# A register load on VectorE split in two, and the third stage's one-hot matrices made by VectorE instead of ScalarE

**Profile.** The page is one execution under the profiler, slowest core; times in us unless marked ns, Lnnn a source line. Parts: engine busy times, 40 slices in busy tenths (PEclk is TensorE's granted clock), DMA queues, the critical chain, the costliest instruction groups (busy, mean ns, idle before and its releaser), DMA issues.

```text
span 7920.9 us, 128626 instructions
## 1 busy us (share of the span) xinstructions
PE 5270.3 (67%) x22602; PEld 3729.4 (47%) x22602; DVE 4214.5 (53%) x11705; ACT 2184.2 (28%) x4501; POOL 5008.0 (63%) x5181
## 2 busy tenths in 40 slices
PE   6999356565000566667999999999766666566565
PEld 3444233333000334335888888888534343333343
DVE  7700366565000455555666666666555555566665
ACT  3445011111000000002655555555311111133332
POOL 0477677776777777775444444444577777677775
PEclk9999677777555787888999999999877777676776
DMA  6454344444000344445554545555433334433434
GB/s 175 140 155 151 77 110 109 110 110 95 4 3 3 103 116 115 116 117 116 138 131 127 128 125 130 130 129 130 104 108 107 109 108 107 95 111 111 113 110 92
DMA packets 806730, 865.05 MB, mean 109 GB/s; under 512 B 582365, under 2 KB 627251, under 8 KB 794021
## 3 DMA queue, kind: packets, MB, share of 16 engines
q0 software_dynamic: 251904, 656.71, 31.8%
q1 hardware_dynamic: 498374, 60.19, 5.3%
q10 hardware_dynamic: 56412, 147.72, 5.0%
HBM read 713.27 MB, written 148.72 MB: 109 GB/s over the span
## 4 chain that ended last, share of the span: by engine, by line
PE 31%; issue 17%; POOL 14%; DVEq 13%; DMA 11%; DVE 11%; SPq 2%; ACT 1%; POOLq 0%; ACTq 0%
PE ps L1369 17%; POOL r_src L428 11%; DVEq L757 10%; PE ps L1451 4%; DVE acc L790 3%; PE ps L1462 3%; DMA arena<-t_rel,rec 2%; DMA arena<-t_h,rec 2%; POOL arena L452 2%; DMA arena<-t_x,rec 2%; DMA rec<-r_dst 2%; DVE onehot L783 2%; DMA arena<-t_y,rec 2%; PE ps L1387 2%; DVE acc L1010 1%
## 5 line engine op out<-in xcount | busy, mean ns | idle before, releaser
L1369 PE MATMUL ps<-arena,onehot 128*128 128x256 f32 (+1 forms) x4992 | 1886.4, 508 | 1866.9 <-DVE onehot L783 865.7
L1369 PEld LDWEIGHTS ps<-arena,onehot 128*128 128x128 f32 x4992 | 1094.9, 245 | 2579.0 <-issue 1795.3
L790 DVE TENSOR_TENSOR acc<-acc,ps 128x256 f32 (+1 forms) x3328 | 1396.8, 420 | 1035.7 <-PE ps L1369 977.5
L452 POOL DMA_INDIRECT arena<-t_pg,rec x832 | 803.1, 965 | 1080.4 <-DMA rec<-r_dst 489.1
L783 DVE TENSOR_SCALAR onehot<-lane,rec 128x128 f32<-128x128 f32 x2496 | 719.6, 301 | 1187.0 <-DMA rec<-r_src 612.0
L428 POOL DMA_INDIRECT r_src<-scat x800 | 949.9, 1187 | 515.6 <-issue 509.5
L452 POOL DMA_INDIRECT arena<-t_y,rec x832 | 792.9, 953 | 351.1 <-issue 179.9
L452 POOL DMA_INDIRECT arena<-t_rel,rec x832 | 791.8, 952 | 320.8 <-issue 189.6
L452 POOL DMA_INDIRECT arena<-t_x,rec x832 | 792.4, 952 | 294.5 <-issue 168.1
L452 POOL DMA_INDIRECT arena<-t_h,rec x832 | 792.1, 952 | 289.5 <-issue 202.8
L1369 PE MATMUL ps<-arena,early 128*128 128x256 f32 x1664 | 622.7, 505 | 512.9 <-DVE early L780 259.6
(11 more groups left out here) (185 smaller groups left out, 8673.1 us busy)
## 6 DMA issues: line engine op xcount, KB each, us to landing
t_rel<-arena ACTq DMA_DIRECT2D x98, 1024.0 KB, 4.1
rec<-r_dst SPq DMA_DIRECT2D x1664, 3.0 KB
early<-in_edge_attr SPq DMA_DIRECT2D x832, 32.0 KB
arena<-t_rel,rec POOLq DMA_INDIRECT x832
arena<-t_h,rec POOLq DMA_INDIRECT x832
arena<-t_pg,rec POOLq DMA_INDIRECT x832
arena<-t_x,rec POOLq DMA_INDIRECT x832
arena<-t_y,rec POOLq DMA_INDIRECT x832
```

Source lines behind the costliest of these rows:

```text
L452: pool.indirect_dma_start(out=G[:, s, 0:width], out_offset=None, in_=table, in_offset=bass.IndirectOffsetOnAxis(ap=r[:, column:column + 1] ...
L790: V.tensor_tensor(a, a, bank[:, 0:width], ALU.add).then_inc(done[L], 1)
L1369: T_.matmul(ps[j % 4][:, 0:width], rows_of, G[:, j % U, 0:width], start=True, stop=True).then_inc(summed[L], 1)
```

**Timings so far.**

| what | value |
|---|---|
| time, median of 3 | 7908.59 us (7903.19 to 7911.84) |
| profiled execution: its time, its span | 7922.67 us, 7920.9 us |
| busy PE, DVE, ACT, POOL | 5270.3, 4214.5, 2184.2, 5008.0 us |
| third stage, about 3735 to 5600 us: busy PE, DVE, ACT | 1711.74, 1234.60, 1076.24 us |
| chain that ended last, by engine | PE 31%, issue 17%, POOL 14%, DVEq 13%, DMA 11%, DVE 11%, ACT 1% |
| of it the register load, line 757 | 10% |
| ACT one-hots, lines 1249 and 1252 | 282.2 us (832 of 386 ns), 211.9 us (416 of 509 ns) |

**Reference program.**

```python
x = layernorm(x + rgcn(x, w, weight, gate, src, dst, edge_type))      # stage 1
x = layernorm(x + segment_sum((x @ W.T + b)[dst], src))               # stage 2
# stage 3, the layer with edge features:
ei   = concat([x[src], edge_attr])                                    # 256 + 64
core = maximum(ei @ W1 + b1, 0) @ W2 + b2
msg  = sigmoid(ei @ Wg + bg) * core
out  = layernorm(segment_sum(msg, dst) + x) * gamma + beta
x = layernorm(x + out)
x = layernorm(x + two_mean_layers(x))                                 # stages 4 and 5
```

**Change tried.** DVE's load of 16 or 17 registers becomes a load of 16, and, in the turns that normalize a block, a second load of one register. In the third stage `hot_pair` on ACT (|lane - local| twice, then relu(1 - it), for two tiles) goes, and DVE makes four one-hots with one comparison of `lane` and `local`, both broadcast, in every second step; `local` changes its sign, and TensorE's wait counts groups of four tiles instead of pairs.

```diff
             def load_blocks(k, c, node):
-                regs = blk_regs + [node_reg] if node else blk_regs
-                dve.load(regs, tbrow[32 * k:32 * k + 1, bass.ds(c * ENTRY, len(regs))])
-
-            def load_node(k):
-                dve.load([node_reg], tbrow[32 * k:32 * k + 1, TURNS * ENTRY + BODY:(TURNS + 1) * ENTRY])
+                dve.load(blk_regs, tbrow[32 * k:32 * k + 1, bass.ds(c * ENTRY, BODY)])
+                if node:
+                    load_node(k, c)
+
+            def load_node(k, c):
+                dve.load([node_reg], tbrow[32 * k:32 * k + 1, bass.ds(c * ENTRY + BODY, 1)])
...
-            def locate(c, i):
+            def hot_quad(c, i):
 
                 par, h = i * CH // U, i * CH % U
+                dve.wait_ge(rec_in[i], c * PER[2] + (BEFORE[2] + PER[2]))
                 if h == 0:
-                    dve.wait_ge(rec_in[i], c * PER[2] + (BEFORE[2] + PER[2]))
                     dve.wait_ge(rec_in[i + 1], c * PER[2] + (BEFORE[2] + PER[2]))
-                    dve.wait_ge(hot[2], c * PAIRS + (U // 2 * (par + 1)))
                     dst_of = rec[:, par * U * RW:(par + 1) * U * RW].bitcast(F32).rearrange("p (t w) -> p t w", w=RW)[:, :, 2]
-                    V.tensor_tensor(local[:, par, :], node0[:, bass.ds(c * BODY + par * U, U)], dst_of, ALU.subtract)\
+                    V.tensor_tensor(local[:, par, :], dst_of, node0[:, bass.ds(c * BODY + par * U, U)], ALU.subtract)\
                         .then_inc(located, 1)
+                    dve.wait_ge(located, c * 2 + (par + 1 + TURNS * 2))
+                V.tensor_tensor(onehot[:, h:h + CH, :], lane[:, :].unsqueeze(1).broadcast_to([P, CH, P]),
+                                local[:, par, h:h + CH].unsqueeze(2).broadcast_to([P, CH, P]), ALU.is_equal)\
+                    .then_inc(hot[2], 1)
...
                     if p % 2 == 0:
-                        locate(c, p // 2)
+                        hot_quad(c, p // 2)
                         if not (last and p == PAIRS - 2):
                             attr_low(c, p // 2 + 1)
...
-            def hot_pair(c, p):
-
-                h = 2 * p % U
-                act.wait_ge(located, c * 2 + (p // (U // 2) + 1 + TURNS * 2))
-                act.wait_ge(done[2], c * BODY + (2 * p + BODY - U + 2))
-                for t in range(2):
-                    A.activation(onehot[:, h + t, :], lane[:, :], ACT.Abs, bias=local[:, 2 * p // U, h + t:h + t + 1])\
-                        .then_inc(apart, 1)
-                act.wait_ge(apart, c * BODY + (2 * p + 2))
-                A.activation(onehot[:, h:h + 2, :], onehot[:, h:h + 2, :], ACT.Relu, scale=-1.0, bias=ones[:, 0:1])\
-                    .then_inc(hot[2], 1)
...
                     hidden(c, p)
                     gate_of(c, p)
-                    hot_pair(c, p)
...
             def D_(c, p):
 
 
-                pe.wait_ge(hot[2], c * PAIRS + (p + 1 + PAIRS))
+                pe.wait_ge(hot[2], c * RING + (p // 2 + 1))
```

More of the change, by code:

```diff
@@ L210, in program @@
         located = sem("located")
-        apart = sem("apart")
         ones_in = sem("ones_in")
@@ L258, in _ @@
             sp.sem_inc(summed[2], 2)
-            sp.sem_inc(hot[2], PAIRS)
             for k, a in enumerate((src, dst, edge_type)):
@@ L811, in edge_adds @@
                     ch.leave(TURNS - NODE)
-                load_node(HALF[L])
+                load_node(HALF[L], TURNS)
                 dve.wait_ge(done[L], TILES + BODY)
@@ L1046, in edge2 @@
                 add_pair(TURNS - 1, PAIRS - 1)
-                load_node(0)
+                load_node(0, TURNS)
                 dve.wait_ge(done[2], TILES + BODY)
```

**Effect.** New time over old: 1.0155, so slower.

The changed kernel takes 8032.75 us (median of 4, 8022.16 to 8043.81) against 7910.22 us of the kernel before (4 runs): ratio 1.0155, 95% interval 1.0139 to 1.0171, so 122.5 us slower. Its profiled execution spans 8027.8 us, 106.9 us more than that of before; that of before took 7922.67 us, 12 us over its median, so traces show some 16 us less of the difference than the medians.

What follows compares the result with a forecast made beforehand. The prediction took the register load to hold the chain, which runs on DVE beside it in the third stage. It summed 7908.6 + 30 (load) + 50 (one-hots) to about 7988 us, range 7920 to 8050.

Steps and rivals of the forecast that it cites:

- 30 us for the load: Head of every DVE turn, all five stages: splitting the register load adds about 0.15 us a turn, together 30 us.
- 50 us for the one-hots: Third stage, DVE: two of four comparisons per turn count 0.6 and 0.8 us in roughly 39 turns, about 50 us.
- Freeing ACT brings little: Third stage: ACT gives up two 0.39 us and one 0.51 us operation a pair, which frees little for DVE.
- those at p = 0 and 6 cost nothing: Third stage, DVE: p = 6 falls into the 5 us wait for GpSimd's rstd, p = 0 replaces the wait for ACT's attr_high.
- those at p = 2 and 4 count: Third stage, beside the load where the chain runs on DVE: 0.6 and 0.8 us in turns with a long load.
- The strongest way to the other side: Third stage: DVE idle time swallows one-hots, freed ACT saves about 1.2 us in most turns, near 7885 us; faster 0.12.

**Why the prediction was right, and where its sum was short.**

The prediction said slower, 7988 us in a range of 7920 to 8050, as the sum of 30 us for the load and 50 us for the one-hots. Measured were 8032.75 us: the direction and the range hold, and the sum is short by 45 us. In the traces the third stage grew by 75.2 us where the sum has about 56 (50 and a fifth of the 30), and the other four by 30.6 us where it has 24; most of the rest, some 16 us, is the difference between the profiled executions and the medians.

**The main cause of the measured outcome** is a wait of TensorE that comes once per turn. Two of the four comparisons that DVE now makes in a turn stand ahead of it and make it longer, and behind it TensorE's clock was granted at half more often and for longer. In the turns with a long load TensorE waited 2.4 us on average for hidden_low (the low half of the hidden values) before and 3.2 us after, and the third stage had 136.5 us at half clock (1.2 GHz of 2.4) before and 242.4 us after. With the comparisons at p = 2 and 4 left out the changed kernel was 58.1 us slower than before instead of 122.5, with 112.6 us at half clock. With matmuls put into that wait and DVE's program as it was, it was 38.3 us slower instead of 122.5, and the kernel before with the same matmuls 19.2 us faster; the distance between the two fell from 122.5 to 57.5 us. So about 65 us of the loss are the clock (the intervals leave some 20 us to either side), and the other 57.5 us are the load and the comparisons themselves. The traces give 56 us for the clock: with these matmuls in both kernels the third stages differ by 19.5 us instead of 75.2.

The second load is no part of the longer wait: with the load split alone it was 2.45 us, with the comparisons alone 3.24 us. Nor does the length of the wait alone say how long the clock stays at half. In the changed kernel a wait of 3.36 us was followed by none of it and others of 3.3 us by a long stretch; with the split alone the third stage had 81.9 us at half clock, fewer than the 136.5 before at nearly the same wait, and with the comparisons alone 173.1 us, fewer than the 242.4 with both, again at the same wait. What else decides is not shown, so a part of the difference between single traces may be chance; the times with the matmuls in the wait and with comparisons left out are medians of four or more executions, and they carry the argument.

The turns of the third stage show the same without any experiment: the 34 with a long load between the first and the last that normalize a block. Their mean length in us, by how long the clock was at half in them, number of turns in brackets:

| kernel | never | a shorter time | a longer time |
|---|---|---|---|
| before | 37.39 (13) | 38.33 (15) | 40.11 (6) |
| changed | 38.14 (3) | 39.18 (6) | 40.92 (25) |

At equal clock the change costs 0.75 to 0.85 us a turn. What it did besides was to move 19 of 34 turns into the last column. At 0.8 us for each of 34 turns that makes 27 of the 71 us by which these turns grew together, and leaves 44 us for the clock.

Point by point:

- *The split load saves nothing and costs about 0.15 us a turn, 30 us in all five stages.* Right, a little low. There is no step between 16 and 17 registers: 3.61 us for 16 and 3.83 us for 17, and the lone load takes 0.32 us besides its address instruction of 57 ns. The first operation that uses a loaded register came 0.23 us later. The four stages without other change grew by 30.6 us, and the split alone made the kernel 40.2 us slower.
- *Freeing ACT brings little.* Right. ACT's busy time in the third stage fell from 1118 to 696 us, and DVE's waits for ACT there by about 60 us, but DVE then waits for TensorE (58.8 us for the gate sum instead of 24.9), or does its new work, in their place.
- *Of the four comparisons per turn those at p = 0 and 6 cost nothing, those at p = 2 and 4 count.* Right. Leaving out the first two gave back 6 us, leaving out the other two 64 us.
- *They count 0.6 and 0.8 us in about 39 turns, 50 us.* This is the term that was mis-sized: without these two the kernel was 64 us faster, and the third stage grew by 75.2 us, of which some 6 would be the load's. The step that failed is the silent assumption that a delay on DVE is worth its own length. At full clock it was worth less: with matmuls in the wait of both kernels DVE came to the end of the wait 1.0 us later after the load, but the turns with a long load were only 0.63 us longer (38.21 and 37.58 us in those without any half clock), and the third stage 19.5 us. Through the clock it was worth more. Two errors of opposite sign, of which the clock was the larger.
- *The strongest way to the other side, DVE's idle time swallows the one-hots and a freed ACT shortens the turn, near 7885 us.* It did not come: DVE's attr_low did lose its wait for ACT (49.5 to 2.3 us), but stood behind the new comparison and started 0.57 us later after the load than before.

A sign of it lay in the profile before: twelve matmuls behind the wait took 2.56 us in one turn's chain of waits and the same twelve 1.43 us one step later (start, us, what):

```profile
5312.94 2.56 PE ps L1451 x12
...
5318.45 1.43 PE ps L1451 x12
```

The prediction read that wait as a place where DVE's work is hidden, which the runs confirm for work that falls into it, and did not ask what work ahead of it does to TensorE. The Trainium skill, in "TensorE: Matmul & The Clock Gate", section "HAM oscillation — how this bites in real kernels", tells of a matmul loop that waits for a DMA in every round and whose matmuls start cold after it. The trace agrees in part, with 2.56 against 1.43 us for equal matmuls behind a wait for DVE; but not in every round, since 13 of the 34 turns before had no half clock. The same page, section "What's actually happening", lists two states of the clock, 1.2 and 2.4 GHz. The trace agrees: 0.5 and 1.0 are the only granted shares in it.

What stays open: after the change the stretch from the add that lets the next records be fetched to DVE's step behind rstd was 0.3 us longer (9.81 against 9.52 us), all of it before GpSimd's first gather with the new records (6.52 against 6.23 us); the rest, with the small GpSimd operations in it, took 3.28 us in both. The 0.3 us come with the one-hots on DVE: the gather began 6.54 to 6.62 us after that add in all experiments that have any of the comparisons, also with either half left out, and 6.30 to 6.33 us in those that have none. What makes the records later is not shown.

**What to carry to other kernels.**

Work moved to an engine that is idle on average is free only at the places where that engine waits; look at one turn, and ask which of its steps stand ahead of a wait of another engine. Where TensorE waits once per turn, weigh a longer wait by what the clock does behind it as well: here, in the third stage, it cost more than the work (56 us by the traces, against 19.5). A few repeated matmuls in such a wait, into a bank that is rewritten anyway, show in one run how much of a loss is the clock.

**What the runs showed of the hardware.**

The time of a load of 16 registers follows where it starts, and not only how many registers it fills. An entry has 17 words, so only in every fourth turn does it start at a multiple of four words, and there the same 16 registers take 1.10 us instead of 3.61 us: in the changed kernel all 65 loads of such turns took 1.10 to 1.57 us, the other 195 took 3.60 to 4.05 us. The lone register took 0.31 to 0.32 us in the median in either kind of turn. Two turns of the changed kernel that follow each other, the second with a number divisible by four (line 754 in 5390:5400 and in 5430:5440 us, ns min/median/max):

```profile
L754 DVEq TENSOR_LOAD <-tbrow x1: 3611/3611/3611, 5395.9 to 5395.9; - x1
...
L754 DVEq TENSOR_LOAD <-tbrow x1: 1104/1104/1104, 5436.8 to 5436.8; - x1
```

The Trainium skill, in "Runtime: NRT & Kernel Launch", section "Instruction fetch mechanics", gives about 200 ns per register, in bulk too; the loads that the page describes come from HBM, these from SBUF. The turns between agree (3.61 us for 16 is 0.23 us each, and the 17th adds 0.21 us); the fourth ones don't, with 0.07 us each, and the measurement decides. That the start is the reason is read from the turns in which it comes so; an entry of 20 words would start every load at a multiple of four words, and that was not tried.

TensorE's wait need not be gone for its clock to hold: with the repeated matmuls in it some 0.45 us of it were left in the turn shown, 1.0 us on average in the turns with a long load, and the third stage kept 20.5 us at half clock of 242.4 us.
